# Named activation-table sets, routing ahead of the shared sums, and a reordered hand-over to the expert tiles

**Trace summary.** One profiled execution on the slowest core, in us unless ns is written; L12 is line 12 of the kernel. 1 busy time (PEld: TensorE's weight loads), 2 busy tenths in 40 slices (PEclk: granted clock), 3 DMA queues, 4 the chain that ended last, 5 costly groups with the idle time before them and its releaser, 6 DMA issues.

```text
span 1100.4 us, 25695 instructions
## 1 busy us (share of the span) xinstructions
PE 888.6 (81%) x5423; PEld 783.4 (71%) x5424; DVE 611.6 (56%) x2002; ACT 621.2 (56%) x1475; POOL 546.2 (50%) x445
## 2 busy tenths in 40 slices
PE   2667788877787786631299999999999999899994
PEld 2566677766676675531288888888888888688884
DVE  3367777775777667520145555555555555355552
ACT  3468888887788876300145555555555554355552
POOL 2204444554355446450055666566666664463774
PEclk9878888888788888875699999999999999899998
DMA  7834444544354433358756666677666668865863
GB/s 252 292 143 176 176 174 165 190 176 172 140 187 171 166 144 111 115 161 273 249 103 106 106 105 107 107 163 162 106 108 106 107 104 202 247 114 138 124 108 44
DMA packets 90816, 167.78 MB, mean 152 GB/s; under 512 B 11921, under 2 KB 76049, under 8 KB 86673
## 3 DMA queue, kind: packets, MB, share of 16 engines
q0 software_dynamic: 41728, 63.04, 30.3%
q1 hardware_dynamic: 47888, 103.10, 28.7%
q10 hardware_dynamic: 1152, 1.12, 0.4%
HBM read 76.66 MB, written 90.55 MB: 152 GB/s over the span
## 4 chain that ended last, share of the span: by engine, by line
PE 49%; DMA 19%; ACT 12%; issue 8%; DVE 8%; SPq 2%; POOLq 1%; POOL 0%; ACTq 0%; DVEq 0%
PE bank L1189 13%; PE bank L1191 13%; PE bank L1190 13%; DMA out<-ysb,dest 8%; DMA ring<-split_w 6%; DMA X<-in_x 4%; PE bank L1243 3%; PE bank L1273 3%; ACT ring L630 2%; DVE shl L968 2%; ACT ring L622 2%; ACT ring L592 1%; ACT L597 1%; ACT L610 1%; DMA xl<-lists 1%
## 5 line engine op out<-in xcount | busy, mean ns | idle before, releaser
L562 POOL DMA_INDIRECT out<-ysb,dest x208 | 324.7, 1561 | 282.1 <-ACT ysb L727 145.5
L528 POOL DMA_INDIRECT lists<-ring,pos x192 | 185.6, 967 | 216.6 <-DVE pos L949 157.6
L1060 DVE TENSOR_TENSOR xTl<-bank,xTh 128x256 fp32r<-128x256 f32 x208 | 88.4, 425 | 226.9 <-ACT xTh L711 209.1
L716 ACT ACTIVATE hTh<-bank 128x256 fp32r<-128x256 f32 x208 | 80.1, 385 | 203.2 <-PE bank L1273 201.4
L1189 PE MATMUL bank<-ring,xTh 128*128 x416 | 184.7, 444 | 2.3 <-issue 1.5
L1190 PE MATMUL bank<-ring,xTh 128*128 x416 | 165.6, 398 | 0.0
L1191 PE MATMUL bank<-ring,xTl 128*128 x416 | 165.6, 398 | 0.0
L711 ACT ACTIVATE xTh<-bank 128x256 fp32r<-128x256 f32 x208 | 80.2, 385 | 127.6 <-PE bank L1243 127.2
L1189 PE MATMUL bank<-ring,hTh 128*128 x416 | 134.7, 324 | 0.3 <-DVE hTl L1066 0.3
L1243 PE MATMUL bank<-cs,xl 128*128 128x128 f32 x416 | 80.4, 276 | 62.5 <-DMA xl<-lists 62.5
L1066 DVE TENSOR_TENSOR hTl<-bank,hTh 128x256 fp32r<-128x256 f32 x208 | 88.4, 425 | 76.2 <-ACT hTh L716 75.7
(11 more groups left out here) (153 smaller groups left out, 1921.5 us busy)
## 6 DMA issues: line engine op xcount, KB each, us to landing
xl<-lists SPq DMA_DIRECT2D x208, 136.5 KB, 2.1
split_w<-ring SPq DMA_DIRECT2D x16, 1536.0 KB, 5.0
ring<-split_w SPq DMA_DIRECT2D x16, 1536.0 KB, 6.6
ring<-in_weights SPq DMA_DIRECT2D x17, 768.0 KB, 5.5
X<-in_x POOLq DMA_DIRECT2D x16, 512.0 KB, 4.7
out<-X SPq DMA_DIRECT2D x16, 512.0 KB, 3.4
out<-ysb,dest POOLq DMA_INDIRECT x208, 3.9
lists<-ring,pos POOLq DMA_INDIRECT x192, 2.7
```

The lines of the kernel that those rows point to most:

```text
L528: nc.gpsimd.indirect_dma_start(out=lists, out_offset=bass.IndirectOffsetOnAxis(ap=pos[p][:, i:i + 1], axis=0), in_=x2[p][:, j, :], in_offs ...
L562: nc.gpsimd.indirect_dma_start(out=rows, out_offset=bass.IndirectOffsetOnAxis(ap=dest[u][:, 0:1], axis=0), in_=ysb[u][:], in_offset=None, ...
L716: nc.scalar.activation(hTh[:, u % 2].rearrange("p k t -> p (k t)"), p_hT[u % 2][:, 0:FF], ACT.Copy).then_inc(s_hh, 1)
L1060: nc.vector.tensor_tensor(xTl[:, u % 2].rearrange("p k t -> p (k t)"), p_xT[u % 2][:, 0:D], xTh[:, u % 2].rearrange("p k t -> p (k t)").bi ...
```

**Old kernel.**

| what | value |
|---|---|
| time, median of 3 (range) | 1100.44 us (1096.47 to 1104.64) |
| profiled execution: time, span | 1102.28 us, 1100.4 us |
| mean granted TensorE clock | 0.902 |
| PE, DVE, ACT, POOL busy, whole span | 888.6, 611.6, 621.2, 546.2 us |
| PE, DVE, ACT, POOL busy, 200 to 400 us | 153.25, 141.36, 165.07, 96.29 us, clock 0.85 |
| PE busy in 475 to 500, 500 to 520, 520 to 540, 540 to 560 us | 5.66, 1.80, 9.96, 9.58 us |
| PE, DVE, ACT, POOL busy, 560 to 1000 us | 433.23, 240.79, 224.02, 256.67 us, clock 0.99 |

**Task.**

```python
xn = _layernorm(x)                                   # 64 x 128 x 256
h = xn @ W                                           # W: 256 x 128
e = leaky_relu(h @ a[0] + swap(h @ a[1]), 0.2) + -1e9 * (1 - adj)
x = x + concat([softmax(e) @ h, h])

xf = _layernorm(x).reshape(8192, 256)
shared = _swiglu(xf @ shared_gate_up.T) @ shared_down.T
affinity = sigmoid(xf @ gate_w.T)                    # 16 experts
_, sel = top_k(affinity + expert_bias, 3)
gating = affinity[sel] / (affinity[sel].sum() + 1e-9)
routed = sum over the 3 of gating * (_swiglu(xf @ gate_up[e].T) @ down[e].T)
out = x + shared + routed
```

**Change tried.** ScalarE names its table set: silu's before the two silu products, and one that has both natural log and exp behind them. TensorE does `ranks` ahead of the shared down product; VectorE does `positions` ahead of the shared sums and of the low halves of the rows. The spare rows are padded at the start. The counts get a semaphore of their own (`s_counted`), and both engines that pad the lists wait for it instead of for the table; ScalarE does so ahead of its late step. SyncE loads the weights of experts 0 and 1 ahead of the padding, those of expert 2 behind the first five list loads, those of 3 to 6 at tiles 0, 2, 4 and 6 of the loop, and later ones (7 onwards) four tiles later than before, counted by the loop.

```diff
+LOADED = 2 * (RING - 4)
@@ sync
+            sp.wait_ge(s_const, 16 * CONSTS)
+            sp.dma_start(lists[E * REGION:E * REGION + P, :], pad).then_inc(s_pad_spare, 16)
...
             sp.wait_ge(s_wout[0], 16 * (E // 2))
             sp.wait_ge(s_wout[1], 16 * (E // 2))
-            sp.wait_ge(s_const, 16 * CONSTS)
-            sp.dma_start(lists[E * REGION:E * REGION + P, :], pad).then_inc(s_pad_spare, 16)
-            sp.wait_ge(s_rows, 1)
-            for e in range(0, E, 2):
-                pad_list(sp, e, s_pad[0])
-
             for e in range(2):
                 wait(sp, s_w, 16 * e)
                 sp.dma_start(ring[:, e].bitcast(F32), split_w[e]).then_inc(s_w, 16)
+            sp.wait_ge(s_counted, 1)
+            for e in range(0, E, 2):
+                pad_list(sp, e, s_pad[0])
             stages(sp, (-1, store_group), groups=late_groups)
-            sp.wait_ge(s_w, 16 * 2)
-            sp.dma_start(ring[:, 2].bitcast(F32), split_w[2]).then_inc(s_w, 16)
+            sp.wait_ge(s_rows, 1)
...
             for m in range(AHEAD):
                 load_tile(m, m)
-            for e in range(3, RING):
-                sp.wait_ge(s_w, 16 * e)
-                sp.dma_start(ring[:, e].bitcast(F32), split_w[e]).then_inc(s_w, 16)
+            sp.wait_ge(s_w, 16 * 2)
+            sp.dma_start(ring[:, 2].bitcast(F32), split_w[2]).then_inc(s_w, 16)
 
             def step_b(j, u, r):
                 if listed(j, AHEAD):
                     load_tile(j + AHEAD, (u + AHEAD) % 8)
-                if listed(j, -4) and not (isinstance(j, int) and j == 4):
-                    next_expert(j - 4)
+                if isinstance(j, int) and j % 2 == 0 and j < LOADED:
+                    e = 3 + j // 2
+                    sp.wait_ge(s_w, 16 * e)
+                    sp.dma_start(ring[:, e].bitcast(F32), split_w[e]).then_inc(s_w, 16)
+                if listed(j, -LOADED):
+                    next_expert(j - LOADED)
 
             each_tile(sp, step_b)
+            for m in range(SLOTS + DRAIN - LOADED, SLOTS):
+                next_expert(m)
@@ scalar
             def shared_silu(s, p, r):
+                nc.scalar.preload_act_table_set("silu_and_others")
                 for f in range(KF):
                     act.wait_ge(s_sg[f], s + 1)
                     wait(act, s_sm[f], s)
                     nc.scalar.activation(sgate[:, f], p_s[f][:], ACT.Silu).then_inc(s_ssg[f], 1)
+                nc.scalar.preload_act_table_set("natural_log_exp_and_others")
...
-            stages(act, (-1, shared_silu), (-1, high0), (-1, high1), groups=late_groups)
-
-            act.wait_ge(s_rows, 1)
+            act.wait_ge(s_counted, 1)
             for e in range(1, E, 2):
                 pad_list(act, e, s_pad[1])
+            stages(act, (-1, shared_silu), (-1, high0), (-1, high1), groups=late_groups)
@@ vector
-                   (-1, low1), (3, split_next), (1, newton2(3)), (4, split_shared), (-1, sum0), (0, route11),
-                   (-1, sum1), (0, rows_low), (0, positions0), (0, route12), (0, positions1), (0, positions2), by_four=(route10, route12, positions2))
+                   (-1, low1), (3, split_next), (1, newton2(3)), (4, split_shared), (0, route11),
+                   (0, positions0), (0, route12), (0, positions1), (0, positions2), (-1, sum0), (-1, sum1),
+                   (0, rows_low), by_four=(route10, route12, positions2))
...
-            nc.vector.tensor_copy(counts_i[:], cnt[0:1, :])
+            nc.vector.tensor_copy(counts_i[:], cnt[0:1, :]).then_inc(s_counted, 1)
@@ tensor
-                   (2, transpose_prob), (3, project), (2, attend), (-1, shared_down), (0, ranks), (3, score_sums),
+                   (2, transpose_prob), (3, project), (2, attend), (0, ranks), (-1, shared_down), (3, score_sums),
```

More of the change, by code:

```diff
@@ L287, in build @@
         s_tb = sem("table_steps")
+        s_counted = sem("counts_ready")
         s_rows = sem("table_rows")
```

**Forecast.** It took a ring of short steps through ScalarE, VectorE and TensorE to pace the groups, with TensorE standing still in the transition. Terms 38 + 5 + 19 + 18 = 80 gave 1100 - 80 = 1020 us; it predicted 1018 us, range 985 to 1045.

**Outcome.** Run time went down by 6.9%.

The changed kernel takes 1025.45 us (median of 4, 1022.10 to 1027.29) against 1101.68 us for the kernel before on the same chip: a ratio of 0.9309, 95% interval 0.9265 to 0.9354. The profiled execution took 1027.29 us, span 1025.3.

A forecast was written before the change was run, and what follows sets the result against it.

The forecast's parts named there:

- a natural log and an exp behind the named set need no loads of their own: ScalarE in the groups: one silu load and one return stay per group, about 48 of 81 go, 62 us of ScalarE.
- they are worth 38 us, 2.5 us a group: Group stage: fewer table loads on ScalarE take 2.5 us off each of 15 groups, 38 us.
- the chain of two groups: Group stage: the chain gives the loads of L597 and L610 6.4% and 4.3% of 60 us, some 2.9 us per group.
- the new order is worth 5 us: Group stage: earlier ranks and positions take up to a microsecond off VectorE's work behind the sums; 5 us in all.
- The mechanism feared for it: Group stage: ranks wait for ScalarE's copy of h, holding TensorE 4 us in 16 groups, 64 us; slower overall, chance 0.03.
- the hand-over is worth 19 + 18 us: Transition to the tiles: first tile's rows some 19 us sooner; 18 us of TensorE's 20 us gap after five tiles goes.
- the sum of 80 us: Whole kernel: savings of 38 (table loads), 5 (order), 19 and 18 (transition) total 80 us.

The follow-up runs named there:

- the hand-over alone: The kernel before with only padding, weight loads and list loads reordered, table sets and order as before: 1073.83 us, ratio 0.9730 to 0.9796.

**Why the prediction came out right, from sizes that were wrong.**

The main cause of the gain is the two named table sets. With them alone the kernel took 1028.39 us against 1099.85 beside it, 71.5 us less; the whole change, with everything else in it, took 1025.45 against 1101.68, 76 us less. What the rest brought and what it cost nearly cancel. The prediction forecast 1018 us, 2 us under its own sum (1100 - 80 = 1020).

- **That a natural log and an exp behind the named set need no loads of their own** was right. 48 of 82 loads went, each 1283 ns in the trace; the prediction had said about 48. The Trainium skill, "ScalarE: Activation LUTs", section "Rules for kernel authors", tells to use the set that has both where both are needed, one load instead of two; the trace agrees, with not one load left at a natural log or an exp of a group.
- **That they are worth 38 us, 2.5 us a group**, was the term that was most mis-sized. The sets alone brought 71.5 us, and the time per group fell from 26.89 to 21.08 us, more than the four loads of 1.283 us that left it. I had counted only what the chain of two groups gave the loads. One wait did shrink by as much: that of TensorE's attention product for ScalarE's copy of the probabilities fell by 2.5 us a group (25.4 us in 8 waits before, 7.4 in 11 with the sets). But the other loads were not free either: the two at the first layer norm's guess, put back into the changed kernel, cost 22.4 us for 30.8 us of loads. And I had left TensorE's clock as it was. The granted clock from 100 to 330 us was 0.84 before and 0.99 with the sets alone, and a matmul of the down product took 418 ns before and 291 then. Of the 5.8 us that a group became shorter, 3.2 were idle time of TensorE and 2.6 were busy time, for the same matmuls.
- **That the new order is worth 5 us** had the wrong sign. Alone it made the kernel slower by 4 us (ratio 1.0015 to 1.0065), and behind the named sets by 14.6 us: with the old order put back the changed kernel took 1010.84 us. The mechanism feared for it, that ranks would wait for ScalarE's copy of h, was seen with all loads in place (27.2 us in 9 groups, 3 us each for the 4 feared), though that kernel lost only 4 us in all; with the sets it is nearly gone (3.2 us in 10 groups). The cost came through an engine that the prediction left out. Earlier positions start GpSimd's twelve scatters earlier; its addition of h, which follows them, then falls in some groups on VectorE's low half, the last step ahead of the down product, which takes 1.94 us or more instead of 0.68; other steps of VectorE are hit too. TensorE waits, and its clock drops: 0.95 against 0.99. With that addition moved ahead of the scatters, and nothing else, the changed kernel took 1003.15 us, 22.3 us less, and the clock was 1.00.
- **That the hand-over is worth 19 + 18 us** was right in its first half and too high in its second. The first tile came 19.1 us sooner relative to the last shared gate: ScalarE's padding now starts some 2 us behind it, ahead of the last silu, and started 17.6 us behind it before. The gap behind the fifth tile shrank by 21.9 us, but tiles five to fifteen took 12.9 us longer: SyncE waits for one weight load to land before it issues the next and the list loads behind it, so two list loads come per landing, and TensorE ran out of rows four times in that stretch, for 1.1 to 2.5 us. Later tiles gave back 3.8 us more: TensorE's waits for list rows there grew from 5.3 to 9.2 us, the longest (6.0 us) where short experts follow one another, whose weights are now issued four tiles later. Alone the hand-over brought 26.0 us, behind the named sets 17.6. In the traces most of the difference is a first group that is stored 7.7 us later. Part of it is that the spare rows wait for the constants and hold the first weight load (issued at 9.70 instead of 4.45 us, ScalarE's first split 3.0 us later); then VectorE waited 6.91 us for an addition of GpSimd behind a late load of X. With slower groups none of that showed: the hand-over alone stored its first group at 106.33 us, the kernel before at 108.09.

So the sum of 80 us for 76 held by luck: a gain taken at half its size covered an order that costs and a hand-over that gives part of its time back. With the parts run alone, 71.5 + 26.0 - 4 = 93.5 us: the parts do not add up, since behind the faster groups the late start shows and the new order brings GpSimd's addition onto the low half.

Open: how much of the sets' 71.5 us comes from the loads' own time, how much from the clock, and how much from GpSimd's additions, which fell on VectorE's selection in seven groups before and in none with the sets; these were not varied apart. Open too: what the two loads at the first guess cost in the old order, and whether the late weights hold back the loads of X.

**What to carry to other kernels.**

Where engines pass small steps around a ring in fixed orders, an instruction that the chain of a group or two does not show may still cost time, and with shorter waits TensorE's clock can rise, as it did here; so do not price a removed instruction by its share of the chain alone (here four loads of a group, 5.1 us, brought 5.8), and look at the clock of the stretch. When one engine's step moves earlier, ask what that starts on engines that are idle, and on whose steps that will fall. Run the parts of a compound change alone: here one part made nearly all of the gain, and another took 15 us of it away.

**What the runs showed of the hardware.**

A subtraction of VectorE from two operands in SBUF took 0.68 us, and 1.94 to 2.34 us in the six groups of the changed kernel in which an addition of GpSimd on SBUF (1.20 us) ran. In each of the six it ended 0.55 to 0.57 us behind the addition's end, however early it had begun: one after the other, and not a slower pace of both. The Trainium skill, "SBUF — State Buffer", section "SBUF: two separate sides", says that such a pair excludes each other for a whole instruction; the trace agrees. GpSimd's addition kept its 1.20 us. VectorE's record begins 0.2 to 0.6 us ahead of the addition's in all six and still ends last, so the records do not show which of the two came first.
